# Rebuilding the three mixture layers of a graph network: one long row buffer, turns inside the tile loop, bias on leaving the bank

**Profile.** How to read it: one execution, slowest core, us unless ns; L and a number is a source line. 1 busy time by engine, 2 the same in 40 slices (tenths; PEclk the granted TensorE clock), 3 DMA queues, 4 the chain that set the end, 5 groups by cost and what they waited for, 6 DMA issues and landing times. The chain is left out here.

```text
span 3000.5 us, 29263 instructions
## 1 busy us (share of the span) xinstructions
PE 2130.2 (71%) x8347; PEld 1126.5 (38%) x8347; DVE 1448.1 (48%) x3126; ACT 681.0 (23%) x2527; POOL 625.0 (21%) x603
## 2 busy tenths in 40 slices
PE   5651987478396664788779999985571995695572
PEld 4651454255242111333334444332351452352352
DVE  8861973201456887676444655644105015405311
ACT  4520101031114884222112233330020101100120
POOL 2775000300204772777100000000101000000101
PEclk9995998569698996899889999987576997797576
DMA  5350100334414774666210000000443000000243
GB/s 93 76 183 17 50 34 1 111 119 144 131 42 131 209 209 88 192 194 194 53 56 8 1 1 1 1 1 27 149 149 98 7 0 19 32 0 7 77 128 130
DMA packets 142229, 237.26 MB, mean 79 GB/s; under 512 B 50599, under 2 KB 68873, under 8 KB 142126
## 3 DMA queue, kind: packets, MB, share of 16 engines
q0 software_dynamic: 51104, 113.76, 14.1%
q1 hardware_dynamic: 74692, 94.58, 10.7%
q10 hardware_dynamic: 16330, 27.69, 2.8%
HBM read 186.17 MB, written 49.72 MB: 79 GB/s over the span
## 5 line engine op out<-in xcount | busy, mean ns | idle before, releaser
L862 POOL DMA_INDIRECT x_slots<-xn,pos_i x40 | 47.5, 1187 | 1508.9 <-DVE pos_i L999 1497.7
L1458 PE MATMUL bank<-pv,w 128*125 128x512 f32 x352 | 191.1, 659 | 39.4 <-DVE pv L1489 39.3
L1222 POOL DMA_INDIRECT kg<-k_rows,idx x176 | 171.2, 973 | 208.4 <-issue 205.7
L610 PE MATMUL bank<-ident,xn 125*128 125x125 f32 x280 | 55.0, 361 | 211.9 <-DVE xn L579 193.2
L1277 PE MATMUL bank<-q,wT 125*128 125x512 bf16 x528 | 150.3, 399 | 74.8 <-DVE prod L1314 74.7
L1222 POOL DMA_INDIRECT vg<-v_rows,idx x176 | 182.0, 1034 | 99.1 <-issue 92.1
L1784 DVE TENSOR_REDUCE mxp<-bank 125x1 f32<-125x500 f32 (+1 forms) x240 | 123.7, 584 | 161.6 <-PE bank L1666 161.6
L141 POOL DMA_INDIRECT edge_table<-rec,pos_i x157 | 166.2, 1059 | 105.9 <-DVE pos_i L445 55.7
L1259 ACT ACTIVATE prod<-prod 128x64 f32<-128x64 f32 x704 | 171.0, 244 | 39.9 <-DVE prod L1314 39.1
L1031 DVE COPY ys<-bank 128x512 f32<-128x512 f32 x52 | 36.0, 692 | 298.2 <-PE bank L917 295.0
L1873 PE MATMUL bank<-A,xn 125*128 125x500 f32 (+1 forms) x480 | 168.3, 512 | 1.8 <-PEq L552 1.8
(11 more groups left out here) (436 smaller groups left out, 3765.1 us busy)
## 6 DMA issues: line engine op xcount, KB each, us to landing
xs<-x_slots SPq DMA_DIRECT2D x34, 512.0 KB, 3.7
y_slots<-ys SPq DMA_DIRECT2D x52, 256.0 KB, 2.3
row<-edge_keys SPq DMA_DIRECT2D x20, 512.0 KB, 5.1
x_slots<-blank SPq DMA_DIRECT2D x14, 512.0 KB, 8.1
w1s<-in_L_ffn_W_dram ACTq DMA_DIRECT2D x12, 512.0 KB, 4.3
w2s<-in_L_ffn_W_dram ACTq DMA_DIRECT2D x12, 512.0 KB, 6.1
count_matrix<-A SPq DMA_DIRECT2D x10, 610.4 KB
A<-count_matrix ACTq DMA_DIRECT2D x10, 610.4 KB
```

What stands on the lines that cost most here:

```text
L1222: nc.gpsimd.indirect_dma_start(out=into[:, h * G + g, :], out_offset=None, in_=source, in_offset=bass.IndirectOffsetOnAxis(ap=index[:, h * ...
L1458: nc.tensor.matmul(y, w[:, h], pv[:, h], start=False, stop=False, skip_group_check=True).then_inc(used[h], 1)
```

**Old kernel.**

| what | value |
|---|---|
| median of 3 runs | 2995.66 us (2991.04 to 2997.43) |
| the profiled execution | 3002.28 us, its span 3000.5 us |
| busy share | TensorE 71%, VectorE 48%, ScalarE 23%, GpSimd 21% |
| granted TensorE clock, mean | 0.851 |
| tiles in the three expert loops (copies out of the bank, L1031) | 52 |
| first slot load of the first mixture asked for, at | 585.2 us |
| first product of the first mixture's tile loop, at | 649.2 us |

**Computes.**

```
logits = x @ router_w                              # 1250 x 8
expert_weights, expert_indices = top_k(softmax(logits), 2)   # L0; argmax in L1 and L3
hidden = act(x @ w1[e] + b1[e])                    # 512 -> 256; gelu, gelu, relu
y      = hidden @ w2[e] + b2[e]                    # 256 -> 512
output = sum over the chosen e of weight * y
...
L3: the rows are scaled by their best probability first, and the result is put in order of expert
```

**Patch.** One stage now does the norm, the turning and the router's products; the products of a tile follow the turning of the next. The weights of four experts, and the second bias spread over 128 partitions, are asked for in that stage. In `experts` all slots are loaded into one long buffer, without waits between the loads; a tile is copied by VectorE to a staging piece, turned between the two products of the tile before it, and copied out by ScalarE, as before. VectorE adds the second bias when it copies a result out of the bank, into the tile's place in the long buffer, and the store goes from there. In the second mixture the load of the count matrix stands behind the slot loads on SyncE's queue; before it stood on ScalarE's, in the stage of the router.

```diff
-            w1s = sb("w1s", [128, 2, K, FF], F32, c)
-            w2s = sb("w2s", [128, 2, F2, D], F32, c)
+            w1s = sb("w1s", [128, WB, K, FF], F32, c)        # WB = 4
+            w2s = sb("w2s", [128, WB, F2, D], F32, c)
+            b2b = sb("b2b", [128, NX, D], F32, c)
...
+            def loads(sp):                                    # called in norm_and_route
+                sp.dma_start(b1r[:], a[b1].rearrange("e (f p) -> (e f) p", p=128)).then_inc(moe_b_ld, 16)
+                load_weights(sp, 0)
+                sp.dma_start(b2b[:].rearrange("p e d -> p (e d)"), ...).then_inc(moe_b_ld, 16)
+                for e in range(1, WB):
+                    load_weights(sp, e)
...
@@ norm_and_route, TensorE
+                    def logits(t):
+                        pe.wait_ge(kept, t + 1)
+                        for k in range(K):
+                            last = nc.tensor.matmul(bank[0:P, 2, t * NX:(t + 1) * NX], xT[:, k, t * P:(t + 1) * P], wr[:, k, :], start=(k == 0), stop=(k == K - 1))
+                        return last
+                    for t in range(T):
+                        pe.wait_ge(normed, t + 1)
+                        for k in range(K):
+                            last = nc.tensor.transpose(bank[:, t % 2, k * P:(k + 1) * P], dst[:, t, k * 128:(k + 1) * 128], ident[0:P, 0:P])
+                        last.then_inc(turned, 1)
...
+                        if t >= 1:
+                            logits(t - 1)
+                    logits(T - 1).then_inc(made, 1)
...
@@ experts, SyncE
-                    with sp.Fori(0, MTL // 4) as j:
-                        for b in range(2):
-                            sp.wait_ge(t_kept, j * 4 + (b * 2 + 2))
-                            sp.dma_start(xs[:, b], v[:, bass.ds(j * 2 + b, 1)].rearrange("p n u d -> p (n u) d")).then_inc(xs_ld[b], 16)
+                    for j in range(LOADS):
+                        sp.dma_start(xs[:, 2 * j:2 * j + 2], v[:, 2 * j:2 * j + 2]).then_inc(xs_ld[j], 16)
+                    if later is not None:
+                        later(sp)
...
+                    with sp.Fori(0, used) as n:
+                        sp.wait_ge(y_kept, n + 2)
+                        sp.dma_start(v[:, bass.ds(n, 1)], xs[:, bass.ds(n, 1)]).then_inc(y_stored, 16)
...
@@ experts, TensorE
+                    def turn():
+                        for k in range(K):
+                            last = nc.tensor.transpose(bank[:, 4, k * 128:(k + 1) * 128], stage[:, k * 128:(k + 1) * 128], ident[:])
+                        last.then_inc(t_made, 1)
...
-                    for t in range(T):
-                        if t >= 2:
-                            pe.wait_ge(bias_added, t - 1)
-                        nc.tensor.matmul(bank[0:P, 2 + t % 2, :], gT[:, t, :], b2s[:], start=True, stop=True).then_inc(bias_made, 1)
-                    with pe.Fori(0, MTL // 4) as j:
-                        ...
+                    pe.wait_ge(staged, 1)
+                    turn()
                     for e in range(NX):
...
                         with pe.Fori(expert_tiles[e], expert_tiles[e + 1]) as n:
+                            pe.wait_ge(t_kept, n + 1)
                             for g in range(F2):
                                 for k in range(K):
-                                    last = nc.tensor.matmul(bank[:, g, 0:128], w1s[:, b, k, g * 128:(g + 1) * 128], xsT[:, k, bass.ds(n * 128, 128)], ...)
+                                    last = nc.tensor.matmul(bank[:, g, 0:128], w1s[:, b, k, g * 128:(g + 1) * 128], xsT[:, k, :], ...)
                                 last.then_inc(h_made, 1)
+                            pe.wait_ge(staged, n + 2)
+                            turn()
                             pe.wait_ge(y_kept, n + 1)
...
@@ experts, ScalarE
+                    def keep(n):
+                        act.wait_ge(t_made, n)
+                        nc.scalar.copy(xsT, bank[:, 4, :].rearrange("p (k n) -> p k n", k=K)).then_inc(t_kept, 1)
...
                             for g in range(F2):
                                 act.wait_ge(h_made, n * F2 + (g + 1))
                                 nc.scalar.activation(hid[:, g, :], bank[:, g, 0:128], func, ...).then_inc(h_kept, 1)
+                            keep(n + 2)
...
@@ experts, VectorE
-                            nc.vector.tensor_copy(ys[:, b], bank[:, 2, :]).then_inc(y_kept, 1)
+                            dve.wait_ge(xs_ready, n + 2)
+                            dve.wait_ge(t_made, n + 1)
+                            nc.vector.tensor_copy(stage, xs[:, bass.ds(n + 1, 1)].rearrange("p a d -> p (a d)")).then_inc(staged, 1)
+                            dve.wait_ge(y_made, n + 1)
+                            nc.vector.tensor_tensor(xs[:, bass.ds(n, 1)].rearrange("p a d -> p (a d)"), bank[:, 2, :], b2b[:, e], ALU.add).then_inc(y_kept, 1)
```

More of the change, by code:

```diff
@@ L46 @@
 SLOT_TILES = 28
+WB = 4
 NEG = -1.0e30
@@ L671, in _, with norm_and_route @@
                         nc.vector.tensor_tensor(to[:, t], to[:, t], tmp[:, t % 2], ALU.add).then_inc(summed, 1)
-        def route(w, bias, gate, mode, pmax=None, picks=None, prefetch=None):
+        def norm_and_route(src, dst, w, bias, gate, mode, pmax, picks, scale, shift, loads):
+            stats = sb("stats", [P, T, 6], F32, c)
+            mv = sb("mv", [P, T, 2], F32, c)
+            std = sb("std", [P, 3, T], F32, c)
+            gb = sb("gb", [P, 2, D], F32, c)
             wr = sb("wr", [128, K, NX], F32, c)
@@ L681, in route @@
             m = sb("m", [P, 6, T], F32, c)
-            ld, made, step, shifted, exped = (sem(n) for n in ("router_loaded", "logits_made", "step", "logits_shifted", "exped"))
+            counted, merged, var_made, std_made, rstd_made = (sem(n) for n in ("counted", "merged", "var_made", "std_made", "rstd_made"))
+            scaled, normed, turned, kept, affine_ld = (sem(n) for n in ("scaled", "normed", "turned", "kept", "affine_loaded"))
+            ld, made, step, lg_shifted, exped = (sem(n) for n in ("router_loaded", "logits_made", "step", "logits_shifted", "exped"))
             with nc.Block() as block:
@@ L688, in _ @@
                         sp.dma_start(br[:], spread(a[bias])).then_inc(ld, 16)
+                    loads(sp)
                 @block.tensor
                 def _(pe):
-                    pe.wait_ge(ld, 16 if bias is None else 32)
+                    def logits(t):
[3 more added lines that the diff above has]
+                        return last
                     for t in range(T):
+                        pe.wait_ge(normed, t + 1)
                         for k in range(K):
[L695 to L706, removed]
+                            last = nc.tensor.transpose(bank[:, t % 2, k * P:(k + 1) * P], dst[:, t, k * 128:(k + 1) * 128], ident[0:P, 0:P])
+                        last.then_inc(turned, 1)
+                        if t == 1:
+                            pe.wait_ge(ld, 16 if bias is None else 32)
+                        if t >= 1:
+                            logits(t - 1)
+                    logits(T - 1).then_inc(made, 1)
+                @block.scalar
+                def _(act):
+                    act.wait_ge(var_made, 1)
+                    nc.scalar.activation(std[:, 1], std[:, 0], ACT.Sqrt).then_inc(std_made, 1)
+                    for t in range(T):
+                        act.wait_ge(turned, t + 1)
+                        nc.scalar.copy(xT[:, :, t * P:(t + 1) * P], bank[:, t % 2, 0:K * P].rearrange("p (k n) -> p k n", k=K)).then_inc(kept, 1)
+                    if mode == "two" or pmax is not None:
+                        act.wait_ge(lg_shifted, 1)
                         nc.scalar.activation(p[:], q[:], ACT.Exp).then_inc(exped, 1)
@@ L727, in first_best @@
                         chain(nc.vector.tensor_tensor(oh_, i8[:].unsqueeze(1).to_broadcast([P, T, NX]), wide(m[:, 5]), ALU.is_equal))
+                    for t in range(T):
+                        nc.vector.bn_stats(stats[:, t], src[:, t]).then_inc(counted, 1)
+                    for t in range(T):
+                        dve.wait_ge(counted, t + 1)
+                        nc.vector.bn_aggr(mv[:, t], stats[:, t]).then_inc(merged, 1)
+                    dve.wait_ge(merged, T)
+                    nc.vector.tensor_scalar(std[:, 0], mv[:, :, 1], 1e-5, None, ALU.add).then_inc(var_made, 1)
+                    if scale is not None:
+                        dve.wait_ge(affine_ld, 32)
+                        for t in range(T):
+                            nc.vector.scalar_tensor_tensor(dst[:, t], src[:, t], mv[:, t, 0:1], gb[:, 0], ALU.subtract, ALU.mult).then_inc(scaled, 1)
+                    dve.wait_ge(std_made, 1)
+                    nc.vector.reciprocal(std[:, 2], std[:, 1]).then_inc(rstd_made, 1)
+                    dve.wait_ge(rstd_made, 1)
+                    for t in range(T):
+                        if scale is None:
```

(165 more changed lines are left out.)

73 lines of the change are left out of this document (27 added, 46 removed).

**Forecast.** The prediction took TensorE and what feeds it to bound the mixtures. Its terms, 140 - 52 + 20 + 27 + 6 = 141 us saved from 2995.7, gave 2855 us, with 8 in 10 between 2815 and 2905.

**Outcome.** The kernel now needs 5.1% less time.

The kernel after takes 2839.55 us (median of 4 runs, 2838.01 to 2841.67) against 2993.54 us for the kernel before on the same chip: a ratio of 0.9485, 95% interval 0.9474 to 0.9497, or 154 us less. TensorE is busy 71% of the span as before, and its mean granted clock is 0.869 where it was 0.851.

The account below looks back on a forecast made before the run.

Parts of the forecast that it names:

- Time ahead of the first tile: Mixtures, scatter to first tile: bias products leave, loads run ahead; about 42, 42 and 56 us go, 140 us in all.
- Turns in the loop: Tile loops of the mixtures: every tile now holds a turn at 1.0 us, so 52 tiles cost 52 us.
- Weights: Tile loops of the mixtures: four weight buffers take away most weight waits, 20 us saved over the three.
- Joined router: Norm and router stage: products run among the norm's turns; old turns' time, a wait and a stage's end saved, 27 us.
- Short steps: Ahead of the scatter: six or so short steps give about 2 us a layer, 6 us in the sum.
- The path: In the mixtures, the path to the end was said to run through TensorE and what feeds it.
- The named way to slower: Tile loop: ScalarE's copy forces two table reloads a tile, 1.283 us each, copy exposed; 165 us lost, about 3020 us.

**Why the prediction held, and which of its terms did not.**

The forecast was 2855 us with 2815 to 2905; the kernel takes 2839.55 us, a gain of 154 us where 141 were forecast. The main cause of the gain is the stretch between the scatter's last instruction and the first tile's product, in which the kernel before made the second-bias products, loaded and turned all slots, and paused: over the three mixtures it fell from 187 to 35 us, by 152.5 us. Runs of the kernel before show what it was made of. With the second bias left out and nothing else changed, the kernel took 28 us less. With five buffers for slot loads in place of two, so that loads no longer waited for turns, it took 51 us less. With both it took 74 us less, and this stretch still took 101 us. The last 66 us of the stretch went only with the change itself. In them lie the turns, which moved into the loop and cost about 22 us there (51 turns at 0.44 us), and a pause of TensorE, 4.6 us a layer, at which the old code read the tiles' bounds into registers; the new code reads them ahead of the first turn. No run undid either by itself, so this last part is read from the code and the two traces, and not shown by an experiment.

Term by term:

- **Time ahead of the first tile, forecast 140 us saved.** Counted as the forecast counts it, from the first slot load to the first product, the layers took 64.1, 50.5 and 50.4 us, and now take 6.1, 6.1 and 6.2: 146.7 us saved. What stays is 6 us a layer, not the estimated 8. The other 5.8 of the 152.5 us lie ahead of the first load, in the second mixture: its first load was asked for 11.7 us after the scatter's last instruction, beside 5.6 and 5.1 us in the other two, and is now asked for after 5.5 us. The count matrix had still been loading while that scatter ran; that this was the reason was not tested.
- **Turns in the loop, forecast 52 us lost. This is the step that was mis-sized.** The price of 1.0 us came from turns in the old stretch, where TensorE waited for loads 40% of the time and its granted clock was 0.50 to 0.55. In the third mixture's loop the clock is 1.00 once the first tile is past, and a turn takes 0.44 us; with every turn made twice the first and third loops grew by 0.41 us a tile. The term is 22 us. The Trainium skill, in "TensorE: Matmul & The Clock Gate", section "HAM oscillation — how this bites in real kernels", tells of a loop whose waits for loads keep the clock low; the trace agrees, and with five buffers, which took those waits away, the same turns ran at 0.86 to 0.93.
- **Weights, forecast 20 us saved.** This size came near by luck. The loops of the kernel before held 11.1 us of waits for weights, in five waits. With two buffers in place of four the new kernel is 24 us slower, but 18.5 us of that lie in the second mixture, where the count matrix now loads beside the weights and TensorE waits 34.3 us for them; the third mixture gives 5.6 us and the first nothing.
- **Not foreseen: the second mixture's loop, 60.5 to 82.0 us.** The count matrix's loads now stand behind the slot loads and run beside the loop. ScalarE was held up to 7.90 us in issuing a weight load and made TensorE's input late (12.1 us of waits), weights came late (4.6 us), and products ran slower. With those loads moved to the next stage the loop took 59.4 us. It is not all a loss of the change: before, the same loads ran in the router's stage, where the router's products waited 15.8 us for a small load, against 4.3 us in the first mixture. The cost moved, and moving it once more returned 16 of 22.6 us as waits elsewhere.
- **Joined router, forecast 27 us; 22.6 measured.** In the first and third mixtures it was 4 us each, half of the forecast 9; the second gave 14, and there the wait just named had been 11.5 us longer than in the first. The forecast counted the old turns' time as saved. The joined stage ran 22.8 us on TensorE without a gap, at a clock of 0.50, so the turns were added to the products, not hidden behind them.
- **Short steps, forecast 6 us; 6.9 measured.**

Against the sum 140 - 52 + 20 + 27 + 6 = 141 stand 152.5 - 25.0 + 22.6 + 6.9 = 157 us between the profiled executions' stages; the -25.0 of the loops answers to the forecast's -52 + 20. The path and the main saving were right. That the total came so near is in part luck: the turns were overpriced by 30 us, and the unforeseen loss of about 22 us in the second mixture's loop took most of that back.

The named way to slower was a table load of ScalarE at every copy in the loop. There were seven loads in all over the 37 tiles of the two gelu loops and none in the third. The kernel before, with the copies ahead of the loop, had the same seven, so the copy in the loop added none. The Trainium skill, in "ScalarE: Activation LUTs", section "Table sets: the hidden batching unit", says that cheap functions such as copy are in every table set; the trace agrees.

**What to carry to other kernels.**

Price an operation that is to move into another loop by the granted clock of its new place: the turn of one tile, four transposes of 128 by 128, took 1.0 us in stretches full of waits at a clock of 0.50 to 0.55, and 0.44 us between two products at 1.00. A stage in which loads wait for the consumer's buffers is paid twice, in waits and in clock, and deeper buffers alone returned 51 of 154 us here. Ask what a large transfer runs beside: the count matrix cost 11 to 23 us in each of its three places, as a wait for a small load, as late weights, or as long issues on an engine that also makes another engine's input. Look for issue instructions that take microseconds.

**What the runs showed of the hardware that was not expected.**

In the joined stage TensorE was busy for 22.8 of 22.8 us with turns and with router products of 8 columns, and the granted clock was 0.50 throughout. The windows of the first and third mixture (the second's shows the same), and then the router's products by themselves in the kernel before, without a gap for 17 us:

```profile
507.30:530.10 22.80, 22.80 (x113) 22.72 (x112) 2.21 (x5) 6.48 (x10) 0.00 (x0) 0.50 0.42 147
2673.10:2695.90 22.80, 22.80 (x113) 22.73 (x112) 2.21 (x5) 6.48 (x10) 0.00 (x0) 0.50 0.43 148
...
517.90:534.90 17.00, 16.97 (x80) 16.87 (x80) 0.00 (x0) 0.00 (x0) 0.00 (x0) 0.50 0.00 0
```

Stretches of turns alone, with gaps, reached 0.86 to 0.93 once five buffers fed them, so being busy did not by itself go with a high clock. And issuing can hold an engine for long: with the count matrix's loads moved to the norm behind the second mixture, SyncE took 33.34 us to issue the ten of 610 KB, and that stage, whose engines meet at its end, waited 8.15 us for it.
